# Attention and expert kernel: where the next chunk's scores, the last state and the first two chunks' work stand

## The edit

Three places are edited. In the first two chunks ScalarE takes the root for chunk 0 and the squares of chunk 1 ahead of the value copies of chunk 0, and VectorE scales chunk 1 before it forms the features of chunk 0. At the turn between the stages, the transposes, features and scores of own chunk 0 are spread among the last values and the last state but one, and the last state comes behind the scores. In the loop over own chunks, from its second iteration on, the first two score parts of the next chunk stand between the two halves of the output on TensorE, and ahead of the copy of the keys and queries on ScalarE.

```diff
@@ TensorE
+            eng.wait_ge(s["v"], 4 * NO - 2)
+            kq(0)
             values(2 * NO - 1, 0)
+            eng.wait_ge(s["cr"], 2 * NO)
+            scores(0, 0)
             state(2 * NO - 2)
             values(2 * NO - 1, 1)
-            eng.wait_ge(s["v"], 4 * NO - 2)
-            kq(0)
             eng.wait_ge(s["v"], 4 * NO - 1)
             qfT(0, 0)
-            eng.wait_ge(s["cr"], 2 * NO)
-            scores(0, 0)
             eng.wait_ge(s["v"], 4 * NO)
             scores(0, 1)
-            state(2 * NO - 1)
             qfT(0, 1)
             scores(0, 2)
             scores(0, 3)
+            state(2 * NO - 1)
             router(0)
...
                 output(i, 0)
                 if i == 0:
                     kq(1)
+                elif i + 1 < NO:
+                    scores(i + 1, 0)
+                    scores(i + 1, 1)
                 output(i, 1)
                 if i > 0 and i + 2 < NO:
                     kq(i + 2)
-                if i + 1 < NO:
-                    scores(i + 1, 0)
-                    scores(i + 1, 1)
+                if i == 0:
+                    scores(1, 0)
+                    scores(1, 1)
@@ ScalarE
             squares(0)
-            values(0)
             deviations(0)
             squares(1)
+            values(0, 0)
+            values(0, 1)
             deviations(1)
...
+            prefix(NO - 2)
+            kq(0)
+            values(2 * NO - 1, 0)
+            scores(0, 0)
+            values(2 * NO - 1, 1)
             prefix(NO - 1)
-            keep(2 * NO - 2)
-            kq(0)
             qfT(0, 0)
-            scores(0, 0)
             scores(0, 1)
             qfT(0, 1)
             scores(0, 2)
             scores(0, 3)
             router(0)
+            keep(2 * NO - 2)
             for i in range(NO):
                 if i == 0:
                     kq(1)
-                elif i + 2 < NO:
-                    kq(i + 2)
                 if i + 1 < NO:
                     scores(i + 1, 0)
                     scores(i + 1, 1)
+                if i > 0 and i + 2 < NO:
+                    kq(i + 2)
@@ VectorE (key_features split: key_shift is its first part)
                 if ci >= 1 and ci != LAST + 1:
+                    key_shift(ci - 1)
+                if ci > 1 and ci != LAST + 1:
                     key_features(ci - 1)
                 scale(q_n(ci), 128, c0, 512)
+                if ci == 1:
+                    key_features(0)
```

More of the change, by code:

```diff
@@ L727, in squares, with values @@
                 eng.activation(sqb[:, c0:512], qkb[n % 2][:, c0:512], AF.Square).then_inc(s["sq"], 1)
[L729 to L737, removed]
+            def values(ci, w):
+                n = 2 * ci + w
+                eng.wait_ge(s["v_ps"], n + 1)
+                if w == 0 and ci >= NO:
+                    eng.wait_ge(s["st_ps"], ci - NO + 1)
+                v3 = vx[ci % NO].rearrange("p (h c) -> p h c", c=VW)
+                eng.copy(v3[:, 8 * w:8 * (w + 1), 0:64],
+                         vb[n % 3].rearrange("p (h c) -> p h c", c=64)).then_inc(s["v"], 1)
             def deviations(ci):
@@ L768, in _ @@
             squares(0)
-            values(0)
             deviations(0)
             squares(1)
+            values(0, 0)
+            values(0, 1)
             deviations(1)
-            for ci in range(1, 2 * NO):
+            for ci in range(1, 2 * NO - 1):
                 if ci == NO + 1:
                     prefix(0)
-                if ci + 1 < 2 * NO:
-                    squares(ci + 1)
+                squares(ci + 1)
                 if ci > NO + 1:
                     prefix(ci - NO - 1)
[L780 to L783, removed]
+                values(ci, 0)
+                values(ci, 1)
+                deviations(ci + 1)
+                if ci > NO:
                     keep(ci - 1)
@@ L1033, in main_features, with key_shift @@
                                          window(x, 0, [[24, 16], [1, 8], [1, 16]]), ALU.mult)
-            def key_features(ci):
+            def key_shift(ci):
                 k3 = kx[ci % 2].rearrange("p (g f) -> p g f", f=24)[:, :, 0:16]
@@ L1041, in key_features @@
                     shift(xn[ci - NO][:, 0:256].rearrange("p (g f) -> p g f", f=16), 128, 0, 256)
+            def key_features(ci):
                 wrap(kx[ci % 2])
@@ L1047, in key_features @@
                 if ci == 2 * NO - 1:
-                    eng.tensor_copy(xn[NO - 1][:, 256:512].rearrange("p (g f) -> p g f", f=16), k3)
+                    eng.tensor_copy(xn[NO - 1][:, 256:512].rearrange("p (g f) -> p g f", f=16),
+                                    kx[ci % 2].rearrange("p (g f) -> p g f", f=24)[:, :, 0:16])
             def query_wrap(i):
@@ L1086, in _ @@
                     var(LAST + 1, 1, 0, 256, sql)
+                    key_shift(LAST)
                     key_features(LAST)
@@ L1100, in _ @@
                     query_wrap(1)
+            key_shift(2 * NO - 1)
             key_features(2 * NO - 1)
```

## What the kernel has to compute

```python
def _feature_map(x, gamma, beta):
    mu = x.mean(-1, keepdims=True)
    var = ((x - mu) ** 2).mean(-1, keepdims=True)
    xn = (x - mu) * jax.lax.rsqrt(var + EPS_LN) * gamma + beta
    d = xn.shape[-1]
    x2 = (xn[..., :, None] * xn[..., None, :]).reshape(*xn.shape[:-1], d * d)
    return x2 * d ** (-0.5)

def step(state, xs):                 # over chunks of the sequence
    qb, kb, vb = xs
    att = jnp.einsum('bhik,bhjk->bhij', qb, kb)
    att = jnp.where(mask, att, 0.0)
    o = jnp.einsum('bhij,bhjv->bhiv', att, vb) + jnp.einsum('bhik,bhkv->bhiv', qb, state)
    state = state + jnp.einsum('bhck,bhcv->bhkv', kb, vb)
    return (state, o)
# o / (z + EPS_Z), z = q . cumsum(k); then o @ Wo.T
x = _layernorm(x + attention(x))
# w1, w2 of the expert that the last token selects
x = _layernorm(x + 0.3 * ((gelu(x @ w1 + b1) @ w2 + b2) @ Wo + bo))
```

## Where the time went without the edit

| what | value |
|---|---|
| time, median of 3 runs | 663.58 us (661.35 to 695.68) |
| profiled execution: time, span of its slowest core | 659.16 us, 657.3 us |
| TensorE (PE) busy | 605.4 us, 92% of the span |
| VectorE (DVE), ScalarE (ACT), GpSimd (POOL) busy | 331.9, 304.2, 159.4 us |
| TensorE busy in 82 to 204 us (first stage) | 121.52 of 122.00 us, granted clock 1.00 |
| TensorE busy in 204 to 233 us (turn, first outputs) | 23.63 of 29.00 us, granted clock 0.72 |
| TensorE busy in 286 to 321 us (four own chunks) | 31.60 of 35.00 us, granted clock 1.00 |
| TensorE busy in 369 to 657 us (expert) | 280.08 of 288.00 us, granted clock 0.99 |

### Profiler output for the unedited kernel

The page is one execution under the profiler, slowest core; times in us unless marked ns, Lnnn a source line. Parts: engine busy times, 40 slices in busy tenths (PEclk is TensorE's granted clock), DMA queues, the critical chain, the costliest instruction groups (busy, mean ns, idle before and its releaser), DMA issues.

```text
span 657.3 us, 12606 instructions; the slowest of 8 cores (650.4 to 657.3 us)
## 1 busy us (share of the span) xinstructions
PE 605.4 (92%) x4283; PEld 312.2 (47%) x4283; DVE 331.9 (50%) x754; ACT 304.2 (46%) x485; POOL 159.4 (24%) x210
## 2 busy tenths in 40 slices
PE   0789999999998899899898999999999999999994
PEld 0345555455544565555555444444444444444442
DVE  5087886789888656867876510061004300350016
ACT  0133333555666647677877455125313531353123
POOL 4000010322112323457756403231002200130000
PEclk9999999999999688899989999999999999999998
DMA  8953367332300201199946893011301121020003
GB/s 133 153 118 53 51 90 130 49 50 34 49 1 32 98 2 33 34 183 190 190 100 114 150 170 64 1 55 42 65 1 63 66 25 40 33 96 1 1 0 160
DMA packets 33293, 48.03 MB, mean 73 GB/s; under 512 B 19648, under 2 KB 19664, under 8 KB 32848
## 3 DMA queue, kind: packets, MB, share of 16 engines
q0 software_dynamic: 9136, 23.09, 22.7%
q1 hardware_dynamic: 24096, 24.15, 13.7%
HBM read 57.71 MB, written 8.39 MB: 101 GB/s over the span
## 4 chain that ended last, share of the span: by engine, by line
PE 79%; DVE 5%; ACT 5%; issue 3%; DVEq 3%; DMA 3%; POOL 0%; ACTq 0%; POOLq 0%
PE p L676 17%; PE p L701 17%; PE p L428 13%; PE p L713 8%; PE p L393 6%; PE p L555 6%; DMA wproj<-xo 3%; PE p L443 2%; ACT qfT L809 2%; PE p L507 2%; DVEq L998 1%; PE p L537 1%; ACT att L822 1%; PE p L526 1%; PE p L497 1%
## 5 line engine op out<-in xcount | busy, mean ns | idle before, releaser
L676 PE MATMUL p<-x1T,wproj 128*128 128x512 bf16 x512 | 111.5, 379 | 0.0
L701 PE MATMUL p<-wo_h,pre 128*128 128x512 bf16 x512 | 111.2, 379 | 0.0
L428 PE MATMUL p<-wproj 128*128 128x512 bf16 x480 | 108.7, 379 | 0.0
L1253 DVE SCALAR_TENSOR_TENSOR xr<-p,feat 128x1024 f32<-128x1024 f32 x8 | 9.8, 1224 | 190.9 <-PE p L713 190.9
L701 PEld LDWEIGHTS p<-wo_h,pre 128*128 128x128 bf16 x512 | 50.1, 98 | 60.4
L676 PEld LDWEIGHTS p<-x1T,wproj 128*128 128x128 bf16 x512 | 49.9, 98 | 60.8 <-issue 1.1
L428 PEld LDWEIGHTS p<-wproj 128*128 128x128 bf16 x480 | 46.8, 98 | 53.6
L248 POOL TENSOR_SCALAR_AFFINE_SELECT att<-att 128x512 bf16<-128x512 bf16 x64 | 51.9, 835 | 66.7 <-ACT att L822 66.6
L910 ACT ACTIVATE wo_h<-p,cf 128x512 bf16<-128x512 f32 x64 | 42.7, 687 | 47.7 <-PE p L676 47.7
L736 ACT CAST vx<-p 128x512 bf16<-128x512 f32 x64 | 37.6, 590 | 51.7 <-PE p L428 50.2
L1031 DVE TENSOR_TENSOR feat<-xn 128x2048 bf16<-128x2048 bf16 x47 | 60.7, 1291 | 0.8 <-issue 0.8
(11 more groups left out here) (189 smaller groups left out, 791.6 us busy)
## 6 DMA issues: line engine op xcount, KB each, us to landing
xr<-xres SPq DMA_DIRECT2D x16, 512.0 KB, 5.6
out<-qfT SPq DMA_DIRECT2D x15, 512.0 KB, 2.6
wproj<-xo POOLq DMA_DIRECT2D x16, 256.0 KB, 5.6
wproj<-xw POOLq DMA_DIRECT2D x16, 256.0 KB, 3.9
wproj<-wv POOLq DMA_DIRECT2D x4, 512.0 KB, 19.2
wo_h<-wo POOLq DMA_DIRECT2D x1, 2048.0 KB, 18.7
xn<-wo POOLq DMA_DIRECT2D x2, 1024.0 KB, 16.9
pre<-wk SPq DMA_DIRECT2D x4, 256.0 KB, 4.8
```

Of the source, the lines that this page charges most:

```text
L428: ins = eng.matmul(vb[n % 3], x[:, 128 * k:128 * (k + 1)], wv3[:, k, 512 * w:512 * (w + 1)], start=(k == 0), stop=(k == 7))
L676: ins = eng.matmul(g, W1E[:, 2048 * k + 128 * ft:2048 * k + 128 * (ft + 1)], x1t3[:, k, :], start=(k == 0), stop=(k == 7))
L701: ins = eng.matmul(g, W2E[:, 1024 * f + 128 * dt:1024 * f + 128 * (dt + 1)], HSB[:, 512 * f:512 * (f + 1)], start=(f == 0), stop=(f == 15))
```

## On the chip

Faster: a run takes 0.51% less time than it did.

The changed kernel took 657.46 us (median) where the kernel before took 661.44 us, each over 20 runs, a few of them disturbed (the cores of a die at a lower clock than in the others, which the ratios, their 95% intervals and all means over runs below leave out). The ratio is 0.9949 (0.9927 to 0.997). Timed once more on another occasion, the same kernel gave 0.9911 (0.9877 to 0.9944). It is faster by half a per cent to nine tenths; 656 us had been forecast against a time before of 663.58 us. The profiled execution has a span of 656.7 us on its slowest core.

The account below looks back on a forecast made before the run. TensorE was taken as busy almost throughout, so only its waits could be saved: 2.3 + 0 + 5.4 = 7.7 us off 663.58, so 656 us, range 648 to 662 us.

Parts of the forecast that it names:

- First chunks: Opening, first chunks: TensorE's 2.77 us wait before the keys of chunk 3 vanishes, part may return as a later wait; 2.3 us gained.
- Turn: From states to outputs: TensorE's 2.48 us hole is filled, but the first output begins within 0.5 us of before; 0 gained.
- Loop: Loop over own chunks: nine waits for ScalarE, 7.4 us together, shrink by about 0.6 us per iteration; 5.4 us gained.
- strongest rival: Whole kernel: first output 2 to 3 us later, VectorE takes back the opening's gain, its residuals set the loop; about 666 us.
- Clock: Granted clock, 0.72 from 204 to 233 us: the gain is larger if it stays up with fewer holes; no size given.

## Afterwards

### Why the prediction came near, and what was off in each part

The main cause of the measured gain is the order of the first two chunks. It takes 3.9 us out of the stretch from the last value matmul of the opening to the last chunk's keys (168.1 to 164.2 us in the mean of eight cores and two profiles), in every kernel that has it; the whole change makes the mean span of the cores 3.5 us shorter in these profiles. Timed alone, the new opening made the mean span 2.7 us shorter over nine runs (653.9 to 651.2 us), though the time of the slowest core hardly shows it (0.9987 of the time before, 0.9954 to 1.002). The rest of the change nets almost nothing: the turn between the stages costs 1.3 us, the loop gives 2.5 us, and about 1.8 us is lost as TensorE's clock stays longer at its lower level. Forecast were 7.7 us less; measured were 4.0 us by the medians (661.44 to 657.46), a ratio of 0.9949, which is 3.4 us, and 0.9911 or 5.9 us when timed again. That the forecast time, 656 us, lies within 1.5 us of the measured one is in part luck: it was taken off a median of 663.58 us that stood on three runs, and the terms missed in opposite directions, the opening by 1.6 us too little and the turn and the loop by 1.3 and 4.7 us too much (the loop with the clock's 1.8 us counted in).

**First chunks: the wait for chunk 1's scaling vanishes, part comes back later, 2.3 us.** The mechanism was right and the term too small. The wait of 2.77 us vanished and nothing came back: the later wait for the same scaling was 1.41 to 1.44 us on every core before and after. Also, the old wait had a price beyond itself. On twelve of sixteen cores (five and seven of eight in two profiles) the clock stood at the lower level for 3.4 us behind it, which cost 1.7 us on each (168.5 against 166.8 us for the stretch). One of the sixteen waited only 1.21 us, so that the mean wait was 2.67 us, and 2.67 + 12/16 x 1.7 is 3.9 us. The row of the slowest core that the forecast read was of one of the cores without this. With the opening's part alone the stretch was 164.3 us too, yet the gain in the time was lost for the most part, as the stretch from the first output to the expert grew by 1.7 us at a lower mean clock in its profile, and the slowest core had 37 us of the lower clock.

**Turn: the hole is filled but the first output comes no earlier, 0 us.** Nearly right: the last state behind the scores did take back what the filled hole gave, and 1.2 to 1.3 us more where a shift of at most 0.5 us had been forecast, since the work put ahead of the last values (1.1 us) was not repaid behind them. With the last state put back to where it was, and all else as changed, the way from the last value matmul to the first output fell to 5.3 us on every core (7.0 to 7.7 us in the changed kernel), the kernel took 0.9922 of the time before (0.9893 to 0.9951), and its mean span over eight runs was 647.7 us, where the changed kernel has 650.4 us in 18 runs and 649.2 us in nine.

**Loop: nine waits, 0.6 us each, 5.4 us.** This is the term that was furthest off: the loop gave 2.5 us, by the straight line through all profiles in the part on the clock below. The cycle was read correctly and an iteration without other hindrance did get shorter, but by 0.4 us (8.6 to 8.2 us), as TensorE still waits 0.46 us for ScalarE's copy. Then the shorter cycle met two limits. The residual rows, loaded while the expert's weights are gathered, now came too late: VectorE waited 0.5 to 3.1 us for them on each core (up to 2.4 us on seven of eight in a second profile) and never in two profiles of the kernel before; with half of the gathers left out the wait was gone on all cores, and nine iterations took 75.6 us instead of 76.9. And two iterations that VectorE sets got longer, the fourth (9.2 to 10.2 us) and the tenth (9.0 to 9.5 us). The forecast had named both a later first output and a loop set by VectorE's residuals as its strongest rival; both came, at a smaller price than its 666 us. Alone, the loop's part made the stretch from the first output to the expert 2.8 us shorter, and the kernel took 0.9977 of the time before (0.9953 to 1.0001). The Trainium skill, "DMA: Bandwidth & Descriptors", section "Queues, rings and completion order", says that each DMA engine takes its queues in turn, packet by packet; that a load and the gathers on another queue delay one another agrees with the waits of up to 3.1 us that went away with half of the gathers.

**Clock: it may stay up with fewer holes.** It went the other way. Between the first output and the expert the mean core spent 21.6 and 20.3 us at 1.2 GHz in two profiles of the kernel before, and 27.0 and 24.9 us in two of the changed one. Over the 88 cores of eleven profiles the length of this stretch follows 142.2 us, less 2.5 us with the new loop, plus 0.36 us for each us at the lower clock, with a scatter of 1.0 us; 5 us more of it cost 1.8 us. The old hole of 2.48 us had become two, of 1.55 and 1.28 us. In both kernels the clock fell at the end of the 2.48 or of the 1.55 us, from 0.6 us before it to 2.5 us behind it, on every core of two profiles of each kernel. With the two filled by 45 idle transposes the lower clock fell to 13.2 us, the stretch to 145.8 us and the kernel to 0.9852 of the time before (0.9764 to 0.994), so at the turn it is the holes. The Trainium skill, "TensorE: Matmul & The Clock Gate", section "A second HAM failure mode: psum-queue depth-cycling", describes a kernel whose short idles between groups of matmuls keep moving the clock between its two levels; this trace agrees, with one to five further falls of 3.4 or 6.8 us in the loop on each core of the changed kernel.

A single profile is a poor sample of this. Over its runs the turn's part alone has 38.4 us at the lower clock in the whole span where the kernel before has 31.9, and a mean span 3.9 us longer; its profile shows 2.7 us of it, and its time 1.0083 of the time before (1.0055 to 1.0111), largely because the profiled execution was the fastest of ten (660.17 us, the median 665.08). The opening's part alone has 31.1 us over its runs and the loop's 33.5.

What stays open: why the turn's part costs 6.5 us of the lower clock by itself and none inside the whole change, which over its runs has 34.8 and 33.5 us with it and 33.9 us without it; and why the opening's part, which leaves the turn and the loop as they were, saves only 0.8 us of the lower clock over the whole span when the 2.6 to 3.0 us behind the old wait are gone.

### What to carry to other kernels

Price a hole of a dense engine by its wait and by the clock behind it, read on several cores and in more than one run: here a wait of 2.77 us was worth 3.9 us. When a loop is shortened, look for what keeps its old pace, above all loads that were on time by less than the gain, and count the gain only for iterations in which no other engine is behind. Work that frees a shared PSUM bank goes first: moved behind the filler, the last state cost 2.0 us, nearly as much as the hole of 2.48 us that the filler closed.

### What was not expected of the hardware

- The clock fell behind a wait of only 2.77 us on twelve of sixteen cores. At the turn it fell behind waits of 2.48 and of 1.55 us, though TensorE had been busy for 121.52 of the 122.00 us up to 204 us. It then stayed at the lower level for 17 to 24 us while TensorE was busy for some 80 to 96% of the time.
- Extra matmuls of no use made a kernel faster: 45 transposes took 13.8 us off the time at the lower clock and 3.7 us off the stretch from the first output to the expert, and over four runs the mean span was 645.9 us instead of 650.4 and 649.2.
- Changing the first 40 us alone changed the mean time at the lower clock 170 us later, from 21.6 to 25.9 us, in one profile of each kernel; its runs bear out about half of that.
- In one execution of the kernel with the last state put back, one core had 3.4 us at the lower clock and four had 30 to 37 us, and their stretches from the first output to the expert took 141.4 us and up to 153.8 us.
